# Score tiles between the products of the two sides of a group, in an attention and mixture-of-experts block

**Profiler page.** One profiled execution on the slowest core, in us unless ns is written; L12 is line 12 of the kernel. 1 busy time (PEld: TensorE's weight loads), 2 busy tenths in 40 slices (PEclk: granted clock), 3 DMA queues, 4 the chain that ended last, 5 costly groups with the idle time before them and its releaser, 6 DMA issues.

```text
span 1399.6 us, 24411 instructions
## 1 busy us (share of the span) xinstructions
PE 1245.0 (89%) x6759; PEld 964.0 (69%) x6760; DVE 1094.5 (78%) x2264; ACT 1151.0 (82%) x2029; POOL 321.9 (23%) x307
## 2 busy tenths in 40 slices
PE   2679999999999999999999999999995239999970
PEld 2457777777777777777777777777774228888860
DVE  6658888888889988889889898889887883443438
ACT  5769999999999999999999999999991226666645
POOL 6000000000111111111111121111112455666645
PEclk9989999999999999999999999999997559999995
DMA  4911111122111112211111131111104001111125
GB/s 127 327 50 37 35 37 47 34 64 74 43 35 35 47 43 68 64 40 42 44 34 37 50 98 38 34 37 42 47 23 181 23 8 43 45 47 47 45 60 155
DMA packets 61731, 83.43 MB, mean 60 GB/s; under 512 B 9360, under 2 KB 38160, under 8 KB 61424
## 3 DMA queue, kind: packets, MB, share of 16 engines
q1 hardware_dynamic: 57136, 73.50, 18.2%
q0 software_dynamic: 4544, 9.32, 2.4%
HBM read 61.35 MB, written 20.38 MB: 58 GB/s over the span
## 4 chain that ended last, share of the span: by engine, by line
PE 84%; DVE 8%; SPq 2%; DMA 2%; issue 2%; ACT 1%; POOL 1%; DVEq 0%; ACTq 0%; POOLq 0%
PE ps_acc L653 51%; PE ps_acc L665 8%; PE ps_s L621 8%; PE ps_s L821 7%; PE ps_acc L809 4%; PE ps_acc L802 2%; SPq L372 2%; DVE stats L1011 1%; DVE acc L1021 1%; DVE tile_hot L1286 1%; DVE z_t L1284 1%; DVE acc L1064 1%; PE ps_acc L829 1%; PE ps_acc L694 1%; DMA gu_raw<-back_dram 1%
## 5 line engine op out<-in xcount | busy, mean ns | idle before, releaser
L913 ACT ACTIVATE e_full<-ps_s 128x1024 f32<-128x1024 f32 x512 | 524.1, 1044 | 53.2 <-PE ps_s L621 53.2
L653 PE MATMUL ps_acc<-e_hi,val_hi 128*128 128x512 f32 x1024 | 431.6, 421 | 0.0
L923 ACT ACTIVATE e_hi<-e_full 128x1024 fp32r<-128x1024 f32 (+1 forms) x512 | 410.4, 870 | 0.0
L653 PE MATMUL ps_acc<-e_lo,val_hi 128*128 128x512 f32 x1024 | 404.8, 395 | 0.0
L653 PE MATMUL ps_acc<-e_hi,val_lo 128*128 128x512 f32 x1024 | 401.4, 392 | 0.0
L1159 DVE TENSOR_TENSOR e_lo<-e_full,e_hi 128x1024 fp32r<-128x1024 f32 x256 | 313.0, 1223 | 63.6 <-ACT e_hi L923 61.8
L1162 DVE TENSOR_TENSOR e_lo<-e_full,e_hi 128x1024 fp32r<-128x1024 f32 x256 | 312.0, 1219 | 0.0
L653 PEld LDWEIGHTS ps_acc<-e_hi,val_hi 128*128 128x128 f32 x1024 | 192.7, 188 | 92.4 <-issue 57.3
L653 PEld LDWEIGHTS ps_acc<-e_hi,val_lo 128*128 128x128 f32 x1024 | 193.2, 189 | 45.5
L653 PEld LDWEIGHTS ps_acc<-e_lo,val_hi 128*128 128x128 f32 x1024 | 193.4, 189 | 32.0
L1157 DVE CAST e_hi<-e_full 128x512 fp32r<-128x512 f32 x256 | 107.4, 419 | 78.3 <-ACT e_full L913 61.5
(11 more groups left out here) (181 smaller groups left out, 1325.8 us busy)
## 6 DMA issues: line engine op xcount, KB each, us to landing
stack_l<-xt_dram SPq DMA_DIRECT2D x128, 128.0 KB
stack_r<-xt_dram SPq DMA_DIRECT2D x256, 64.0 KB
xt_dram<-staged SPq DMA_DIRECT2D x12, 512.0 KB, 6.0
w_head<-w_attn SPq DMA_DIRECT2D x64, 64.0 KB, 1.8
gu_raw<-gu_w SPq DMA_DIRECT2D x1, 4096.0 KB, 12.4
val_hi<-xn_dram SPq DMA_DIRECT2D x6, 512.0 KB, 3.8
val_lo<-xn_dram SPq DMA_DIRECT2D x6, 512.0 KB, 4.9
x_sb<-x SPq DMA_DIRECT2D x4, 512.0 KB, 5.8
```

Of the source, the lines that this page charges most:

```text
L653: last = pe.matmul(ps_acc[j % 2][:, half, :], v[val][:, s, :], e[ring][:, 2 * side + half, :], start=(i == 0 and side == 0 and n == 0), st ...
L913: act.activation(e_full[:, slot % 2, 2 * side:2 * side + 2, :], ps_s[:, 2 * side:2 * side + 2, :], ACT.Exp, scale=SCALE, accum_out=z_sum[j ...
L923: act.activation(e_hi[i % RING][:, units, :], e_full[:, slot % 2, units, :], ACT.Copy).then_inc(hi_act, 1)
```

**Starting point.**

| | before |
|---|---|
| median of 3 runs | 1403.43 us (1402.62 to 1403.91) |
| profiled execution | 1401.32 us |
| span of its trace | 1399.6 us |
| PE (TensorE matmuls) busy | 1245.0 us, 89% |
| ACT (ScalarE) busy | 1151.0 us, 82% |
| DVE (VectorE) busy | 1094.5 us, 78% |
| share of the chain that ended last | PE 84%, DVE 8% |

**Task.**

```
x = x + layernorm(attn(layernorm(x), weight))       # x: 4 x 1024 x 128
x = x + layernorm(ffn(layernorm(x), ...))
...
# attn: 16 heads of size 8; each head weights the full 128 columns
y = x.reshape(b, t, nh, hs).transpose(0, 2, 1, 3)
scores = einsum('bhtk,bhsk->bhts', y, y) / sqrt(hs)
o = einsum('bhts,bsc->bhtc', softmax(scores), x)
return o.transpose(0, 2, 1, 3).reshape(b, t, nh * c) @ weight
# ffn: layernorm, a 128x128 mix, layernorm, top 2 of 8 experts, silu(g) * u, down
```

**Change tried.** In a group, the order on TensorE was: scores of three groups ahead, then `row_work` where there is any, then the products of both sides. Now it is: `row_work`, products of the first side, scores, products of the second side. `weighted` does one side per call. Nothing else is touched.

```
-            def weighted(it, low, j, i):
+            def weighted(it, low, j, i, side):
...
-                if i == 0:
+                if i == 0 and side == 0:
...
-                for side in range(2):
-                    need(pe, split_done, 2 * g + side + 1)
-                    s = side * GROUPS + i
...
-                last.then_inc(pv_done, 1)
+                need(pe, split_done, 2 * g + side + 1)
+                s = side * GROUPS + i
...
+                if side == 1:
+                    last.then_inc(pv_done, 1)
...
                     for i in range(GROUPS):
+                        if i == GROUPS - 1 and j % 2 == 1:
+                            row_work(it, low, j // 2)
+                        weighted(it, low, j, i, 0)
                         if not (low == ITERS - 1 and j == HPI - 1 and i + AHEAD >= GROUPS):
                             scores(it, j, i + AHEAD)
-                        if i == GROUPS - 1 and j % 2 == 1:
-                            row_work(it, low, j // 2)
-                        weighted(it, low, j, i)
+                        weighted(it, low, j, i, 1)
                         if i < 2 and not (low == 0 and j == 0):
                             project(*prev, i)
```

More of the change, by code:

```diff
@@ L647, in weighted @@
                             need(pe, gate_t_ready, m + 1)
-                for side in range(2):
-                    need(pe, split_done, 2 * g + side + 1)
-                    s = side * GROUPS + i
[L651 to L655, removed]
-                last.then_inc(pv_done, 1)
+                need(pe, split_done, 2 * g + side + 1)
+                s = side * GROUPS + i
+                for half in range(2):
+                    for n, (v, e) in enumerate(((val_hi, e_hi), (val_hi, e_lo), (val_lo, e_hi))):
+                        last = pe.matmul(ps_acc[j % 2][:, half, :], v[val][:, s, :], e[ring][:, 2 * side + half, :],
+                                         start=(i == 0 and side == 0 and n == 0),
+                                         stop=(i == GROUPS - 1 and side == 1 and n == 2))
+                if side == 1:
+                    last.then_inc(pv_done, 1)
             def project(it, j, half):
```

**Forecast.** The prediction took a 31.55 us loop through ScalarE, VectorE and TensorE to pace two heads. 22 pairs x 2.3 plus 10 pairs x 0.8 gave 59 us on top of 1403: 1462 us, range 1425 to 1490.

**Outcome.** Change in run time: +7.2%.

The changed kernel takes 1503.64 us (1501.92 to 1505.32, 4 runs) against 1403.03 us for the kernel before, now over four runs: a ratio of 1.0716, with an interval of 1.0698 to 1.0735. It is 100.6 us slower, outside the forecast range of 1425 to 1490 us. The profiled execution, one of 1505.3 us, has a span of 1503.6 us; that of the kernel before, one of 1401.3 us, had 1399.6.

The account below looks back on a forecast made before the run.

Parts of the forecast that it names:

- The loop: Attention: ScalarE's exponentials, VectorE's accumulation, TensorE's row matmuls, 31.55 us for two heads; the next exponentials would start 2.7 us later.
- ScalarE's 0.68 wait can vanish: ScalarE's one wait for scores in two heads of attention could disappear, making the delay 2.0 to 2.7 us, say 2.3.
- The early heads: Attention iterations 0 to 4, without row matmuls and with less tight pacing: an estimated 0.8 us for each of 10 pairs.
- Product data are no concern: In the attention, data for TensorE's products are made more than two groups ahead; no time was added for them.
- the way to another end: ScalarE gets ahead, VectorE's backlog shrinks, its sum is ready before TensorE asks: unchanged, 1403 us; within 0.2% given 0.1.
- The main term: Attention head pairs with row matmuls: 22 pairs, each 2.3 us slower.

**Why the prediction was wrong.**

The main cause of the 100 us is that the next score tiles now stand on TensorE behind three things: a wait for VectorE's sum, the row matmuls (the work for the layers behind the attention, done in every second head) and the six products of the first side. So ScalarE sits idle in the meantime (2.60 us), and its delay comes back through VectorE to the next such wait. It takes both halves of the change. With the row matmuls put back behind the scores, and the scores still between the sides, the kernel took 1423.5 us instead of 1503.6; with the row matmuls ahead of the scores and the products left together it took 1417.7. With the row matmuls put back and ScalarE's copies of the row results moved out of the way as well, it took 1404.6 us, beside 1404.9 for the kernel before.

- *The loop.* The prediction said that what paces two heads is a loop of ScalarE, VectorE and TensorE, 31.55 us long, and that the change lengthens it between VectorE's sum and the next exponentials by 2.7 us. That held: 2.88 us instead of 0.09, so 2.8 more, and VectorE's part was 10.95 us against 10.96. One small reading was off: the 0.59 us from scores to exponentials came from rows in which ScalarE was still at work, and where it waits for the scores it is 0.54 (842.14 to 842.68). The Trainium skill (Trainium Architecture — The Big Picture, Inside one NeuronCore) says that every engine has its own instruction stream and meets the others only through semaphores. The trace agrees: the score tiles' buffer had been read by 838.53, and yet they started at 842.14, behind what stands ahead of them in TensorE's stream.
- *The step that failed: "ScalarE's 0.68 wait can vanish", so 2.0 to 2.7, say 2.3 for two heads.* The prediction took this wait for scores, the only one in ScalarE's part of the loop, off the delay. Instead there were two, 0.64 and 0.72 us, and a loop without any low clock grew by 3.6 us (35.13 against 31.55). What the prediction left out lies at the start of the next head. Its products write into the bank that holds the row results, ScalarE copies these only after the delayed exponentials, and in the new order the next scores stand behind the first six of those products. TensorE stood 1.60 us for the copies, and the scores came late. With the copies ahead of the exponentials in the changed kernel the time fell from 1503.6 to 1469.0 us, which also takes the copies' own time out of the loop. In the order with the row matmuls put back, moving the copies out of the way took it from 1423.5 to 1404.6. Where twelve products stand between the row matmuls and the next head, as with the row matmuls moved ahead alone, the 0.68 us did vanish.
- *A term that was missing: the clock.* Behind nine of TensorE's waits for VectorE, between 0.3 and 1.5 us after the end of the wait, the granted clock fell from 1.00 to 0.50, and products then started 0.42 us apart. With eight matmuls that nothing reads in that wait the clock stayed at 1.00 and 20 loops took 10 us less. The Trainium skill (TensorE: Matmul & The Clock Gate, HAM oscillation — how this bites in real kernels) tells of waits between bursts of matmuls after which the next burst starts at the lower clock. The trace agrees in part: here the burst began at the higher clock and lost it on the way, and it was so at nine of the nineteen waits of 2.2 us or more.
- *The early heads* were put at 0.8 us for two heads over ten pairs, a figure that no row showed. They lost 14.1 us together, 1.4 a pair. They have no row matmuls, but the same wait for VectorE ahead of the scores; no run tried them apart.
- *"Product data are no concern"* held: the products waited for a free bank, hardly for data. And the way to another end that the prediction named, that VectorE's sum would be ready before TensorE asks, did not come: TensorE's wait for it grew from 0.36 to 2.3 us.

In sums, by the two traces, whose spans differ by 104.0 us: 87.5 for the pairs with row work and what follows them (82.7 in 20 loops, 4.8 behind them) where 51 was forecast, 14.1 for the early ones where 8 was, and 2.4 ahead of these, where a transfer landed later. The direction and the path of the delay were right. The main term was too small: 2.3 us for two heads were forecast, 3.6 came at the full clock and 4.1 on average, because a second wait, which the delay itself calls up, was counted as a gain, and because the clock was left out. Even the upper 2.7 would have given only some 1470 us.

**What to carry to other kernels.**

When work is moved in an engine's stream, look at what waits stand in front of it afterwards, and which other engine lives on its output: score tiles that feed the next engine belong ahead of a wait, not behind it. When a delay is worked out along a loop, follow also the buffers that the delayed engine has to free, since these hold up others in turn. And before a new order is blamed or praised, try each part of it alone and with the bystanders out of the way: here the interleaving cost nothing once the row matmuls and the copies stood elsewhere, and 100 us with them in front.

**What was not expected of the hardware.**

Behind a wait of 2.3 us TensorE could fall from the granted clock of 1.00 to 0.50 for a stretch, but not every time: it did at nine of the nineteen waits of 2.2 us or more, and both kinds of wait were 2.2 to 2.35 us long. With the wait filled with matmuls it fell at none of these places. What decides between the nine and the ten was not tried. Nor do delays add up: 15 and 20 us, each by half of the change, made 100 us together. By the timelines, the exponentials follow VectorE's sum after 1.39 us with the row matmuls ahead alone, and after 2.88 with six products in front as well, which delay the scores only where these stand behind the wait too.
